# Earlier experts, a later scatter and a folded layernorm at the end of a two-branch attention kernel

### What does this kernel compute?

```python
xn = layernorm(x)
# first attention: 16 heads of 8, causal
qkv = softmax(causal(qh @ kh.T)) @ vh
ln  = (qkv - mean(qkv)) * rsqrt(var(qkv) + 1e-5) * gamma + beta
s   = ln @ Wo.T
# ffn branch: rmsnorm, 16 query and 4 key heads, causal, gated, then a mixture of experts
x2  = xn + (out * sigmoid(out @ Wg + bg)) @ Wo + bo
h2  = rmsnorm(x2)
top1 = argmax(h2 @ Wr + br)
y   = (u1 * sigmoid(u2)) @ W2[top1] + b2[top1]     # u = h2 @ W1[top1] + b1[top1]
g   = silu(x2 + y)
out = x + s * g
```

### Which lines change?

The experts begin two steps sooner. GpSimd's scatter of a tile's outputs also waits until TensorE has filled the next tile's outputs. The sums of gate input and expert outputs are made in step 285 and for the last chunk first. The last chunk's second layernorm is folded: its raw rows are turned and projected with centred, gamma-scaled weights `WOC = (I - 1/128) diag(gamma) Wo.T` (`CENTRE` is the identity less 1/128), built in step 255 with the row `BWO = beta Wo.T`; the product with the gate then multiplies by the row's inverse deviation, and beta's term is added to the residual by GpSimd. GpSimd also takes the residual adds of the other three chunks. Silus and products of chunks 0 to 2 are spread over the steps behind the last.

```diff
--- before.py
+++ after.py
@@ -132,7 +132,9 @@
 FFN_AT[ROUTED + 4] = [("B", 0)]
 SCATTER = ROUTED + 6
 EXPERTS = SCATTER + 2
-MOE0 = at(NG - 1, 8)
+MOE0 = at(NG - 1, 6)
+
+SUMS = MOE0 + NT + 4
 
 HOLD = (ROUTED + 1, ROUTED + 5, ROUTED + 6)
 
@@ -211,15 +213,23 @@
     MOE_AT.setdefault(MOE0 + j, []).append(("M", j))
 LN_AT = {}
 n = 0
-for k in range(NC):
+for k in range(NC - 1):
     n = max(group_end(NG - 1, k) + LAG + 7, n + 4)
     LN_AT.setdefault(n, []).append(("L", k))
+
+RAW = NC - 1
+RAW_AT = group_end(NG - 1, RAW) + LAG + 2
+LN_AT[RAW_AT] = [("L", RAW)]
+FOLD_AT = {at(NG - 1, 3): [("C", 0)]}
+
+ENDS = (RAW, *range(RAW))
 END = N + LAG + 8
-PROJECT_AT = {at(NG - 1, NS - 2): 0, at(NG - 1, NS - 1): 1}
+FINAL_BANK = (4, 5, 0, 1)
+PROJECT_AT = {at(NG - 1, NS - 2): 0, at(NG - 1, NS - 1): 1, N + 1: 2}
 
 
 def works(n):
-    return [w for table in (FRONT_AT, SHIFT_AT, FFN_AT, LN_AT, MOE_AT) for w in table.get(n, ())]
+    return [w for table in (FRONT_AT, SHIFT_AT, FFN_AT, FOLD_AT, LN_AT, MOE_AT) for w in table.get(n, ())]
 
 
 def bank_uses():
@@ -389,6 +399,9 @@
         UA = FC[:, 1, :].rearrange("p (a n) -> p a n", a=2)
         UT = FC[:, 2, :].rearrange("p (a n) -> p a n", a=2)
         YS = FC[:, 3, :].rearrange("p (a n) -> p a n", a=YRING)
+
+        CENTRE, GWO, BETAS = TRI, CON[:, K_EARLIER:K_EARLIER + P], LAT[:, L_WG:L_WG + P]
+        WOC, BWO, BTH = WOH, CB, LNO[:, 1, :, :]
         XR = [f[:, 3 * 1024:4 * 1024].rearrange("p (t n) -> p t n", n=P) for f in (flat(QA, 0), k0)]
         YN = AOF[:, :, 0:P]
         TH = flat(QA, 2)[:, 0:S].rearrange("p (t n) -> p t n", t=T)
@@ -479,6 +492,10 @@
         s_lt = sem("layernorm_turned")
         s_so = sem("first_attention_projected")
         s_f = sem("ffn_out_ready")
+        s_fo = sem("fold_operands_ready")
+        s_bt = sem("beta_term_ready")
+        s_x3 = sem("beta_term_added")
+        s_op = sem("result_ready_by_pool")
         s_fs = sem("ffn_tanh_ready")
         s_g2 = sem("ffn_silu_ready")
         s_rs = sem("product_ready")
@@ -618,7 +635,7 @@
                     for a in range(YRING):
                         sp.wait_ge(s_y[a], 16 * ((NT + YRING - 1 - a) // YRING))
                     yv = YD[0:S].rearrange("(t p) n -> p t n", p=P)
-                    for c in range(NC):
+                    for c in ENDS:
                         sp.dma_start(YN[:, 4 * c:4 * c + 4, :], yv[:, 4 * c:4 * c + 4, :]).then_inc(s_yl[c], 16)
                 if name == "x":
                     sp.wait_ge(s_sc, 2 * (at(NG - 2, NS - 1) + 1))
@@ -635,7 +652,10 @@
 
             ov = out[0].rearrange("(t p) n -> p t n", p=P)
             for c in range(NC):
-                sp.wait_ge(s_o, c + 1)
+                if c == RAW:
+                    sp.wait_ge(s_o, 1)
+                else:
+                    sp.wait_ge(s_op, c + 1)
                 sp.dma_start(ov[:, 4 * c:4 * c + 4, :], RS[:, 4 * c:4 * c + 4, :]).then_inc(s_out, 16)
             sp.wait_ge(s_out, 16 * NC)
 
@@ -730,7 +750,7 @@
                                  LAT[:, L_BO:L_BO + P].unsqueeze(1).broadcast_to([P, BPC, P]), ALU.add).then_inc(s_xb, 1)
 
             gate_at = {n + 9: k for n, ws in FFN_AT.items() for w, k in ws if w == "O"}
-            first_at = {n - 2: k for n, ws in LN_AT.items() for _, k in ws}
+            first_at = {n - 2 if k < RAW else n: k for n, ws in LN_AT.items() for _, k in ws}
             for n in range(END):
                 if n < N and SEQ[n][1] in DIAGONAL:
                     masks(n)
@@ -771,8 +791,25 @@
                         if i == 0:
                             gp.wait_ge(s_yi, 1)
                         read(gp, ("y", i))
+                        if i + 1 < NT:
+
+                            filled(gp, ("y", i + 1))
                         gp.indirect_dma_start(YD, bass.IndirectOffsetOnAxis(YI[:, i:i + 1], 0), YS[:, i % YRING, :], None)\
                           .then_inc(s_y[i % YRING], 16)
+                if n == N:
+                    gp.wait_ge(s_g2, 1)
+                    filled(gp, ("L", 1))
+                    read(gp, ("C", 0))
+                    gp.tensor_tensor(BTH, TH[:, tiles(RAW), :], BWO.unsqueeze(1).broadcast_to([P, BPC, P]), ALU.mult)\
+                      .then_inc(s_bt, 1)
+                if n == N + 1:
+                    gp.wait_ge(s_bt, 1)
+                    gp.wait_ge(s_xr, 32)
+                    gp.tensor_tensor(XR[1][:, tiles(1), :], XR[1][:, tiles(1), :], BTH, ALU.add).then_inc(s_x3, 1)
+            for c in range(RAW):
+                gp.wait_ge(s_rs, c + 1)
+                gp.tensor_tensor(RS[:, tiles(c), :], RS[:, tiles(c), :], XR[c // 2][:, tiles(c % 2), :], ALU.add)\
+                  .then_inc(s_op, 1)
 
         @block.scalar
         def _(act):
@@ -865,8 +902,11 @@
                     act.activation(XG[:, k % 3, 0:w], bank[:, 0:w], ACT.Copy, scale=col(C_LN2)).then_inc(s_ra, 1)
                 if name == "L":
                     filled(act, key)
-                    act.activation(LNT[:, k * CH:(k + 1) * CH], bank, ACT.Identity, bias=HBETA, scale=HGAMMA)\
-                       .then_inc(s_ra, 1)
+                    lnt = LNT[:, k * CH:(k + 1) * CH]
+                    if k == RAW:
+                        act.activation(lnt, bank, ACT.Copy).then_inc(s_ra, 1)
+                    else:
+                        act.activation(lnt, bank, ACT.Identity, bias=HBETA, scale=HGAMMA).then_inc(s_ra, 1)
                 if name == "M" and k < NT:
                     act.wait_ge(s_hb, k + 1)
                     filled(act, ("up", k))
@@ -890,8 +930,8 @@
                            .then_inc(s_ex, 1)
                 if n == at(NG - 1, NS - 1):
                     read(act, ("y", NT - 1))
-                    for c in range(NC):
-                        act.wait_ge(s_f, c + 1)
+                    for c in ENDS:
+                        act.wait_ge(s_f, ENDS.index(c) + 1)
                         act.activation(TH[:, 4 * c:4 * c + 4, :], XN[:, 4 * c:4 * c + 4, :], ACT.Tanh, scale=0.5)\
                            .then_inc(s_fs, 1)
                 for name, k in works(n):
@@ -1104,17 +1144,28 @@
                     for i in range(min(BPC, NT - BPC * k)):
                         last = pe.transpose(bank[:, i * P:(i + 1) * P], XS[:, BPC * k + i, 0:P], ID)
                     last.then_inc(s_fl, 1)
+                if name == "C":
+                    pe.wait_ge(s_fo, 1)
+                    strips(bank[:, 0:P], CENTRE, GWO)
+                    strips(bank[:, P:2 * P], BETAS, WA[:, 3, :]).then_inc(s_fl, 1)
                 if name == "L":
-                    pe.wait_ge(s_ln, k + 1)
+                    if k == RAW:
+                        read(pe, turn_of(NG - 1, k))
+                    else:
+                        pe.wait_ge(s_ln, k + 1)
                     for i in range(BPC):
-                        last = pe.transpose(bank[:, i * P:(i + 1) * P], LNO[:, k % 2, i, :], ID)
+                        rows = AOA[:, BPC * k + i, :] if k == RAW else LNO[:, k % 2, i, :]
+                        last = pe.transpose(bank[:, i * P:(i + 1) * P], rows, ID)
                     last.then_inc(s_fl, 1)
 
             def project_first(c, bank):
                 read(pe, ("L", c))
+                if c == RAW:
+                    read(pe, ("C", 0))
                 for i in range(BPC):
                     t = BPC * c + i
-                    last = strips(PS[:, bank, i * P:(i + 1) * P], LNT[:, t * P:(t + 1) * P], WA[:, 3, :])
+                    last = strips(PS[:, bank, i * P:(i + 1) * P], LNT[:, t * P:(t + 1) * P],
+                                  WOC if c == RAW else WA[:, 3, :])
                 last.then_inc(s_so, 1)
 
             pe.wait_ge(s_kc, 16)
@@ -1140,12 +1191,12 @@
                     c = PROJECT_AT[n]
                     if c == 0:
                         read(pe, ("up", NT - 1))
+                    elif c == 1:
+                        pe.wait_ge(s_mr, UNITS * NA)
                     else:
-                        pe.wait_ge(s_mr, UNITS * NA)
-                    project_first(c, 4 + c)
-            for c in (2, 3):
-                pe.wait_ge(s_ex, 2 * N)
-                project_first(c, c - 2)
+                        pe.wait_ge(s_ex, 2 * N)
+                    project_first(c, FINAL_BANK[c])
+            project_first(RAW, FINAL_BANK[RAW])
 
         @block.vector
         def _(dve):
@@ -1442,6 +1493,10 @@
                 if name == "B":
                     filled(dve, key)
                     places(bank)
+                if name == "C":
+                    filled(dve, key)
+                    dve.tensor_copy(WOC, bank[:, 0:P])
+                    dve.tensor_copy(BWO, bank[:, P:2 * P]).then_inc(s_rd, 1)
                 if name == "M":
                     if k < NT:
                         if k == 0:
@@ -1489,11 +1544,11 @@
                         for t in range(BPC * k, BPC * (k + 1)):
```

(66 more changed lines are left out.)

### Where does the old version spend its time?

How to read it: one execution, slowest core, us unless ns; L and a number is a source line. 1 busy time by engine, 2 the same in 40 slices (tenths; PEclk the granted TensorE clock), 3 DMA queues, 4 the chain that set the end, 5 groups by cost and what they waited for, 6 DMA issues and landing times.

```text
span 791.1 us, 28722 instructions
## 1 busy us (share of the span) xinstructions
PE 719.5 (91%) x12293; PEld 331.5 (42%) x12293; DVE 557.5 (70%) x1488; ACT 579.0 (73%) x682; POOL 184.5 (23%) x356
## 2 busy tenths in 40 slices
PE   1388999999999999999999999999998999999994
PEld 1143343434444434443434444444444434466652
DVE  6977434878887777776778777777778788445437
ACT  1177887777777887788777787777576777787882
POOL 4363103101031103110311022020212245125341
PEclk9999999999999999999999999999999999999997
DMA  4222343042030002000210002000000051445413
GB/s 125 61 66 64 115 141 94 3 72 67 19 120 4 4 2 61 22 2 3 74 50 2 3 30 94 2 3 2 3 4 2 6 173 40 116 130 168 142 61 92
DMA packets 33956, 44.29 MB, mean 56 GB/s; under 512 B 6582, under 2 KB 26422, under 8 KB 33830
## 3 DMA queue, kind: packets, MB, share of 16 engines
q1 hardware_dynamic: 32438, 39.62, 17.3%
q0 software_dynamic: 1248, 2.57, 0.9%
q10 hardware_dynamic: 144, 0.27, 0.1%
HBM read 31.88 MB, written 10.24 MB: 53 GB/s over the span
## 4 chain that ended last, share of the span: by engine, by line
PE 71%; DVE 17%; ACT 6%; issue 5%; DMA 1%; POOL 0%; POOLq 0%; DVEq 0%; ACTq 0%
PE PS L1008 25%; PE PS L986 22%; PE PS L956 14%; PE PS L915 7%; ACT PR L889 5%; DVE MP L1312 5%; DVE PS L1309 2%; PE PS L1018 1%; DVE KA L1233 1%; DVE OT L1332 1%; DMA XN<-in_x 1%; DVE KA L1195 0%; DVE QA L1213 0%; DVE HS L1223 0%; PE PS L1105 0%
## 5 line engine op out<-in xcount | busy, mean ns | idle before, releaser
L889 ACT ACTIVATE PR<-PS 128x1024 f32<-128x1024 f32 (+1 forms) x576 | 530.8, 975 | 117.2 <-PE PS L986 114.7
L986 PE MATMUL PS<-QA,KA 74*32 74x512 bf16 (+3 forms) x5120 | 331.9, 349 | 9.0 <-ACT PR L889 8.2
L1312 DVE TENSOR_REDUCE MP<-PS 128x1 f32<-128x512 f32 x384 | 255.0, 689 | 72.4 <-PE PS L956 71.1
L1008 PE MATMUL PS<-PR,VA 128*18 128x512 f32 (+3 forms) x2560 | 285.4, 528 | 1.4 <-POOL PR L711 1.0
L956 PE MATMUL PS<-KA,QA 72*32 72x512 bf16 (+3 forms) x2560 | 228.5, 350 | 12.5 <-DVE MP L1312 6.1
L711 POOL TENSOR_SCALAR_AFFINE_SELECT PR<-PR 128x256 f32<-128x256 f32 x256 | 102.7, 418 | 444.8 <-ACT PR L889 440.2
L986 PEld LDWEIGHTS PS<-QA,KA 74*32 74x32 bf16 x5120 | 128.0, 97 | 163.4 <-ACT PR L889 71.5
L1309 DVE CUSTOM_DVE_ANT_0 PS<-PS,CON 128x128 f32<-128x128 f32 (+3 forms) x256 | 124.0, 503 | 44.5 <-PE PS L956 41.5
L956 PEld LDWEIGHTS PS<-KA,QA 72*32 72x32 bf16 x2560 | 69.3, 94 | 134.0 <-DVE MP L1312 52.5
L1008 PEld LDWEIGHTS PS<-PR,VA 128*18 128x18 f32 x2560 | 71.2, 99 | 51.3 <-issue 13.6
L1309 DVE DVE_READ_ACCUMULATOR2_ANT MP<- 128x1 f32 x256 | 36.2, 141 | 0.0
(11 more groups left out here) (170 smaller groups left out, 377.9 us busy)
## 6 DMA issues: line engine op xcount, KB each, us to landing
QA<-q_parts SPq DMA_DIRECT2D x96, 96.0 KB
QA<-in_W SPq DMA_DIRECT2D x16, 450.0 KB
KA<-k_parts SPq DMA_DIRECT2D x48, 96.0 KB
KA<-in_W SPq DMA_DIRECT2D x7, 450.0 KB
q_parts<-QA SPq DMA_DIRECT2D x4, 384.0 KB, 2.6
q_parts<-KA SPq DMA_DIRECT2D x4, 384.0 KB, 3.7
expert_tokens<-ZERO SPq DMA_DIRECT2D x1, 1483.5 KB, 11.2
QA<-expert_tokens SPq DMA_DIRECT2D x5, 258.0 KB, 5.4
```

Source lines behind the costliest of these rows:

```text
L889: act.activation(PR[:, (2 * n + p) % RING, :, 0:w], PS[:, 2 * p:2 * p + 2, 0:w], ACT.Exp)\
L986: last = pe.matmul(PS[r:r + STRIP, hh, start:start + CH - q0], KA[0:ROWS, b, kb // BPC, 0 if ffn else hh, key:key + STRIP], QA[0:ROWS, b, ...
L1008: last = pe.matmul(PS[STRIP * hh:STRIP * hh + 2 * VW, 6, q0:CH], VA[:, slot % 2, kb, hh, VW * (1 - place):VW * (3 - place)], PR[:, (2 * n ...
L1312: dve.reduce_max(top, bank, AX).then_inc(s_mr, 1)
```

### How fast was the old version?

| what | us |
|---|---|
| time, median of 3 runs (lowest to highest) | 793.06 (792.51 to 793.25) |
| the profiled execution's own time | 792.84 |
| its span | 791.1 |
| TensorE busy | 719.5 (91%) |
| ScalarE busy | 579.0 (73%) |
| VectorE busy | 557.5 (70%) |
| GpSimd busy | 184.5 (23%) |

### What was predicted before the run?

The prediction took TensorE as full through most of the last group (20.00 of 20 us) and the end as serial. Saving 4.2 us there, less 0.4 for the fold and a little contention, gave 3.8 us: 789.2 us, range 786.8 to 791.8.

### Faster or slower?

New time over old: 1.0023, so close to no change.

The kernel with the change took 794.91 us (median of 16 runs, 794.57 to 795.92), the kernel before beside it 793.08 us (16 runs): ratio 1.0023, with a 95% interval of 1.0016 to 1.0031. It is slower by 1.8 us. The forecast was 789.2 us.

The account below looks back on a forecast made before the run.

Parts of the forecast that it names:

- the sum: Whole kernel: 4.2 us saved at the end, less 0.4 for the fold and a little for contention, 3.8 us.
- the slower side: Last group: sooner experts, fold's bank and scatter wait cost over 4 us, about 795 us; slower by over 0.2%, chance 0.05.
- its three reasons: Full stage: experts wait for their tokens, the fold's bank holds TensorE up, the waiting scatter delays GpSimd's masks; over 4 us.
- The step on the shift: Last group, TensorE full: two expert steps become plain ones and two plain ones expert steps, effect near zero.
- the prediction's term for the copy that starts sooner: After the last value product: expert sums are over by then, so the last turn's copy starts sooner, 1.4 us gained.
- The term for the fold: Row maxima: one more bank use and about five small VectorE operations, 0 to 1 us lost, 0.4 likely.
- The term for the end: Serial end: sooner copy and folded layernorm; last store lands near 786.9 against 791.1, 4.2 us saved.
- GpSimd as the longer arm: End: GpSimd's power until 779.7, then three adds of 128x512 at 1.28 each, ends at 783.6, VectorE at 782.7.

### Why was the prediction wrong?

**The main cause.** GpSimd's scatter of expert outputs waits for TensorE to have filled the next tile's outputs. That wait turns a small gain into a loss: without it the same kernel took 792.12 us and with it 794.91, and the wait added alone to the kernel before took it from 793.04 to 796.16. With the experts at their old steps it took the rest of the change from 793.03 to 795.32. So it costs 2.3 to 3.1 us in all three pairs, about half of the 5.7 us between the forecast of 789.2 us and the result. The prediction gave it no price in the sum. It stood only in the sentence on the slower side, as a delay of GpSimd's masks, and the masks were not what cost: TensorE's value products waited for GpSimd's masks 1.0 us in all both before and after. That the slower side was named with about 795 us, close to the result, is luck: of its three reasons no wait of the experts for their tokens shows in the last group, and the masks were not late. The fold's bank did hold TensorE up.

**What the wait delays.** GpSimd works in program order. Each scatter is held until TensorE is through with the next tile's outputs (1.8 us later against its step at the turn in step 274, 1.4 us for the last scatter), so the inverse deviations of the second layernorm (a power of 128x4 numbers) behind it come late. VectorE waited 4.3 us for them in three places, against 0.3 us before and 0.3 without the wait, each time in front of expert work that TensorE needs. TensorE stood idle there for 2.1 us with the wait and 0.2 without, and removing it gave back 1.8 us of the steps (a step is one key block against 512 queries; 288 of them stand ahead of the end). The last scatter started at 768.66 us and not at 766.04, the load of the outputs at 771.06 and not 768.44, of which 1.4 us is more than the steps' own delay, and the end was 0.9 us longer. The load itself was slow too: the sums began 4.5 us after its issue, 2.7 us after it in the kernel without the wait. Why is not shown.

In the kernel before, where the expert sums already ran past the last value product, the late last scatter was the greater effect of the wait alone: 0.6 us in the steps, 2.3 us at the end. VectorE waited the same 4.3 us there, but TensorE only 0.8: what a wait of VectorE costs depends on which expert work stands behind it, and the sooner experts made it dearer. A scatter's row of 0.96 us is not its transfer: the load, which waits for the last one to land, went out 2.4 us after the scatter's start, and 3.1 us with the wait alone. This agrees with the Trainium skill, "Perfetto Trace Analysis", DMA Instruction — SWDGE (GPSIMD): such an instruction's reported end is the end of making descriptors, before the data have moved.

**The step on the shift was wrong.** The prediction took two expert steps exchanged for two plain ones as near zero. With the shift alone (experts two steps sooner in the kernel before) the steps lost 2.0 us. This is the second largest part of the miss: even without the wait the kernel's 792.12 us lies above the 791.8 at which the stated range ended. At the start the two expert steps cost 2.2 us more than the plain ones there. Up to step 278 another 1.2 us came: 0.6 of it where the turn (transposition) of expert tokens now meets the turn of a finished chunk in step 275, the rest in steps 260 to 270. From step 282 on only 1.3 us came back, since the step with the third chunk's turn stayed as long as it was: its expert product is gone, and TensorE stands idle for 0.88 us on an eviction that this product of 32 matmuls had covered. What follows the last value product got 1.4 us shorter, the size of the prediction's term for the copy that starts sooner. The whole came to 793.43 us against 793.13, no difference.

**The term for the fold was too small.** The use of a bank for the fold's weights was put at 0.4 us. It costs 0.4 us at both places tried while VectorE still takes row maxima (up to step 256), and 0.8 more in its place right ahead of the turn of expert tokens: TensorE stood idle there for 0.77 us until VectorE had copied the fold's bank. With the fold twelve steps sooner the kernel took 794.19 us in place of 794.91.

**The term for the end was right in mechanism, and its condition was missed.** The gain behind the last value product was put at 4.2 us. Without the wait, shift and fold together made the end 3.7 us shorter (16.9 to 13.2), close to it; with the wait 2.8 us. But the parts need each other: alone, the fold and the new order gave 0.3 us, since VectorE was then still summing expert outputs, and two silus stood ahead of the copy of the last turn, which started 2.9 us behind its product (793.03 us against 793.13, no difference). And what makes the fold pay, the sooner outputs, is bought with 2.0 us of the steps. Even without the wait the 3.7 us at the end meet 3.0 us lost in the steps, and the kernel gains 0.9 us by the medians (792.12 against 793.04) and not 3.8.

**GpSimd as the longer arm was right.** The last residual adds on GpSimd ended at 787.72 + 1.71 = 789.43 us, behind VectorE's last at 788.31. The three took 4.6 us together (1.26 to 1.71 each), and not the 3.8 that 1.28 each, the row that the sum used, gives.

What stays open: the 0.5 us that the shift loses between steps 260 and 270 was read off the step starts and not isolated. The wait and the shift without the fold were not run together, so whether the fold has a part in the wait's greater price in the steps is not shown. The change without the wait and with the fold moved was not run; 792.12 less 0.7 gives an estimate of 791.4 us.

### What carries over to other kernels?

A wait added to one instruction of an in-order engine is a wait for everything behind it: before putting it in, list what that engine does next and who waits for it, and price the last one of the chain, here the scatter that gates the load of all outputs. Work moved sooner by some steps in a full stage isn't neutral: look at which bank and which eviction it meets at the new place, and what it hid at the old one. When several parts shorten the same end, run them alone and together, since here two of them measured nothing alone and 0.9 us together, and a third hid that. Look at the longest stage ahead of such an end as well: 3.7 us gained behind the last product was 0.9 us of the kernel, because the same parts lost 3.0 us ahead of it.

### What did the runs show of the hardware?

In the kernel after, GpSimd's operations on two inputs of 128x512 took 1.26 us where VectorE's operations beside it read at most one of their tensors from SBUF (the add at 781.18), and 1.65 us (a product, at 779.45) and 1.71 us (the last add) where a VectorE operation with two of them ran beside its start. VectorE's last add, 128x512 with both inputs in SBUF, took 1.03 us beside GpSimd's last two adds, where the same operation took 0.69 us in the kernel before, with GpSimd idle. This agrees with the Trainium skill, "SBUF — State Buffer", Who interferes with whom: a VectorE instruction with two SBUF inputs contends with a GpSimd instruction that reads SBUF. So the add that stays on VectorE was 0.34 us slower here once the others were on GpSimd.

TensorE's last 32 matmuls took 1.94 us in the kernel after and 1.08 us in the same kernel without the wait. Busy time and granted clock (PEclk) of the stretch around them, first in the kernel after:

```profile
783.00:786.00 3.00, 1.94 (x32) 1.39 (x32) 2.76 (x9) 0.31 (x1) 2.49 (x2) 0.56 0.00 0
```

and in the kernel without the wait:

```profile
781.00:784.00 3.00, 1.08 (x32) 0.81 (x32) 2.76 (x8) 0.27 (x1) 2.53 (x2) 1.00 0.00 0
```

The columns are the length, the busy time of TensorE, weight loads, VectorE, ScalarE and GpSimd, the granted clock, the DMA share and GB/s. A granted clock of 0.56 is close to the lower of the clock's two levels (1.2 and 2.4 GHz), 1.00 is the upper. In the first kernel TensorE was idle for 0.76 us ahead of the last attention turn (780.62), in the second it ran into it without a gap; whether that is the reason was not tried. Here the lower clock cost nothing, since VectorE was the later one in both: its scaled product started 0.8 us (785.31 to 786.13) and 1.7 us (782.41 to 784.09) after the matmuls had ended.
